# Another order for the token mixer's operations and its seams to the feed-forward passes, on five engines

### What does this kernel compute?

```python
def _ffn(x, w_gate, w_up, w_down):      # fp4_linear rounds x and w to FP4 in blocks of 16
    gate = fp4_linear(x, w_gate)
    y = fp4_linear(x, w_up)
    return fp4_linear(jax.nn.silu(gate) * y, w_down)

def _mixer(x, time_decay, time_mix_k, time_mix_v, time_mix_r, Wk, Wv, Wr, Wo, ln_g, ln_b):
    x = _layernorm(x, ln_g, ln_b)
    last_x = jnp.pad(x[:, :-1], ((0, 0), (1, 0), (0, 0)))
    k = (x * time_mix_k + last_x * (1.0 - time_mix_k)) @ Wk.T
    v = (x * time_mix_v + last_x * (1.0 - time_mix_v)) @ Wv.T
    r = (x * time_mix_r + last_x * (1.0 - time_mix_r)) @ Wr.T
    td = jnp.exp(time_decay)
    # over tokens: den = den * td + exp(k); num = num * td + exp(k) * v
    wkv = _wkv_scan(jnp.exp(k), v, td)  # num / (den + 1e-8)
    return jax.nn.sigmoid(r) * wkv @ Wo.T

x = x + _attention(_layernorm(x), ...)
x = x + _ffn(_layernorm(x), w_gate, w_up, w_down)
x = x + _mixer(_layernorm(x), ...)
x = x + _ffn(_layernorm(x), w_gate, w_up, w_down)
```

### What does the change do?

No operation is added or taken away; their order on the engines differs. The value projection of half 0, the residual of half 0 and the gate mix of half 0 move one step later than their fellows, the mixer's loop has 15 steps instead of 14, and the places in `between` and `early` are others. Cut here are the same kind of moves in ScalarE's and GpSimd's `between`, ScalarE's `early`, and the points of the feed-forward steps at which `between` is called.

```diff
@@ -439,44 +440,35 @@
     if layer == 0:
         pass
     else:
-        if (s, place) == (9, 2):
+        if (s, place) == (9, 6):
             once(rstd, 0)
-        if (s, place) == (9, 5):
+        if (s, place) == (9, 8):
             once(shift, 0)
-        if (s, place) == (9, 10):
+        if (s, place) == (11, 3):
             once(rstd, 1)
-        if (s, place) == (10, 6):
+        if (s, place) == (12, 0):
             once(shift, 1)
-        if (s, place) == (11, 10):
             once(scale, -4)
-        if (s, place) == (12, 3):
+        if (s, place) == (12, 6):
             once(divide, -4)
             once(rstd, 2)
             once(shift, 2)
+        if (s, place) == (12, 7):
             once(scale, -3)
-        if (s, place) == (12, 4):
             once(divide, -3)
             once(scale_back, -4)
             once(rstd, 3)
             once(shift, 3)
+        if (s, place) == (12, 9):
             once(scale, -2)
+        if (s, place) == (13, 0):
             once(divide, -2)
             once(scale_back, -3)
             once(rstd, 4)
             once(shift, 4)
-        if (s, place) == (12, 9):
             once(scale, -1)
+        if (s, place) == (13, 9):
             once(divide, -1)
-            once(scale_back, -2)
-        if (s, place) == (13, 4):
-            once(rstd, 5)
-            once(shift, 5)
-            once(scale, 0)
-            once(divide, 0)
-            once(scale_back, -1)
-            once(rstd, 6)
-            once(shift, 6)
-            once(scale, 1)
 return step, early
         @block.gpsimd
...
@@ gpsimd: token mixer @@
-for s in range(NCH + 6):
-    once(first_column, s - 3)
+for s in range(NCH + 7):
+    residual(s - 7, 0)
+    early(s, 0)
     once(shift, s - 2)
+    mix_value(s - 4, 0)
+    weigh_value(s - 5, 0)
+    early(s, 3)
+    once(rstd, s - 1)
+    first_column(s - 3)
     ratio(s - 5, 0)
-    early(s, 2)
+    early(s, 6)
     ratio(s - 5, 1)
-    early(s, 3)
+    early(s, 7)
+    weigh_value(s - 4, 1)
+    early(s, 8)
     residual(s - 6, 1)
-    early(s, 4)
-    weigh_value(s - 4, 1)
-    early(s, 5)
+    early(s, 9)
     mix_value(s - 3, 1)
-    early(s, 6)
-    mix_value(s - 3, 0)
-    once(rstd, s - 1)
-    residual(s - 6, 0)
-    early(s, 9)
-    weigh_value(s - 4, 0)
-    early(s, 10)
 for s in range(NT + 11):
     ffn(s)
...
@@ scalar: token mixer @@
-for s in range(NCH + 6):
-    once(last_column, s - 4, 1)
-    once(value_parts, s - 4, 1)
-    once(value_parts, s - 4, 0)
+for s in range(NCH + 7):
+    value_parts(s - 4, 1)
+    value_parts(s - 4, 0)
+    once(normalise, s - 3, 1)
+    copy_out(s - 6, 1)
+    early(s, 3)
+    copy_value(s - 5, 0)
     once(normalise, s - 3, 0)
-    copy_value(s - 5, 0)
-    copy_out(s - 6, 1)
-    early(s, 5)
-    once(normalise, s - 3, 1)
+    copy_out(s - 6, 0)
+    early(s, 6)
+    exp_key(s - 4, 1)
     exp_key(s - 4, 0)
-    copy_out(s - 6, 0)
-    early(s, 8)
-    exp_key(s - 4, 1)
+    once(old, s - 3, 2, 1)
+    once(old, s - 3, 0, 1)
     exp_gate(s - 4, 0)
-    once(old, s - 3, 0, 1)
+    once(last_column, s - 3, 1)
     gate_plus_one(s - 4, 0)
     exp_gate(s - 4, 1)
+    once(old, s - 3, 2, 0)
+    gate_plus_one(s - 4, 1)
     once(old, s - 3, 0, 0)
-    gate_plus_one(s - 4, 1)
-    early(s, 15)
-    once(old, s - 3, 2, 1)
+    early(s, 17)
+    once(last_column, s - 3, 0)
     copy_value(s - 4, 1)
-    once(last_column, s - 3, 0)
-    once(old, s - 3, 2, 0)
 for s in range(NT + 11):
     ffn(s)
...
@@ -1404,33 +1394,25 @@
 def between(s, place):
-    if (s, place) == (36, 4):
+    if (s, place) == (37, 0):
         once(turn, 0, 1)
+    if (s, place) == (38, 0):
         once(turn, 0, 0)
-    if (s, place) == (39, 4):
-        once(project, 0, 0, 1)
-        once(project, 0, 0, 0)
-        once(project, 0, 2, 0)
-        once(turn, 1, 1)
-        once(project, 0, 2, 1)
-        once(turn, 1, 0)
-        once(project, 0, 1, 1)
-        once(project, 0, 1, 0)
 for s in range(NT + 11):
     ffn(s, between)
 ffn, early = ffn_pe(pe, 1)
-for s in range(NCH + 6):
+for s in range(NCH + 7):
+    project(s - 5, 1, 0)
     project_out(s - 6, 1)
     project_out(s - 6, 0)
-    once(project, s - 4, 0, 1)
-    once(project, s - 4, 0, 0)
-    once(project, s - 4, 2, 0)
+    project(s - 4, 0, 1)
+    project(s - 4, 0, 0)
     once(turn, s - 3, 1)
-    once(project, s - 4, 2, 1)
+    project(s - 4, 2, 0)
+    project(s - 4, 2, 1)
     once(turn, s - 3, 0)
-    once(project, s - 4, 1, 1)
-    once(project, s - 4, 1, 0)
+    project(s - 4, 1, 1)
 for s in range(NT + 11):
     ffn(s)
...
@@ -1601,15 +1582,19 @@
         if (s, place) == (41, 3):
             once(low, -4)
     else:
-        if (s, place) == (8, 5):
+        if (s, place) == (7, 6):
             once(stats, 0)
+        if (s, place) == (8, 6):
             once(mean, 0)
-        if (s, place) == (8, 11):
             once(stats, 1)
-        if (s, place) == (9, 12):
+        if (s, place) == (10, 0):
             once(mean, 1)
-        if (s, place) == (11, 1):
+        if (s, place) == (11, 3):
             once(maxima, -4)
+        if (s, place) == (12, 2):
+            once(inverse, -4)
+            once(stats, 2)
+            once(mean, 2)
 return step, early
         @block.vector
@@ -1858,56 +1843,53 @@
 def between(s, place):
-    if (s, place) == (31, 1):
+    if (s, place) == (32, 5):
         once(gather, 0)
-    if (s, place) == (35, 0):
+    if (s, place) == (32, 6):
         once(moments, 0)
-    if (s, place) == (35, 1):
+    if (s, place) == (34, 9):
         once(gather, 1)
-    if (s, place) == (35, 9):
+    if (s, place) == (36, 0):
         once(moments, 1)
-    if (s, place) == (38, 7):
+    if (s, place) == (37, 0):
         once(gather, 2)
+    if (s, place) == (38, 6):
+        once(moments, 2)
     if (s, place) == (39, 6):
-        once(moments, 2)
         once(gather, 3)
+    if (s, place) == (40, 0):
+        once(moments, 3)
+    if (s, place) == (40, 6):
+        once(mix, 0, 2, 1)
         once(mix, 0, 0, 1)
-    if (s, place) == (40, 0):
         once(mix, 0, 0, 0)
         once(mix, 0, 2, 0)
-        once(mix, 0, 2, 1)
+        once(scan_den, 0, 1)
         once(scan_den, 0, 0)
-        once(scan_den, 0, 1)
-        once(moments, 3)
-        once(denominator, 0, 0)
-    if (s, place) == (40, 6):
         once(gather, 4)
-        once(denominator, 0, 1)
-        once(inverse, 0, 0)
-        once(mix, 1, 0, 1)
 for s in range(NT + 11):
     ffn(s, between)
 ffn, early = ffn_dve(dve, 1)
-for s in range(NCH + 6):
+for s in range(NCH + 7):
+    once(mix, s - 4, 2, 0)
+    early(s, 0)
+    once(scan_den, s - 4, 1)
     scan_num(s - 5, 0)
+    early(s, 2)
     once(scan_den, s - 4, 0)
-    early(s, 1)
+    early(s, 3)
+    once(gather, s)
+    denominator(s - 4, 0)
     scan_num(s - 5, 1)
-    once(scan_den, s - 4, 1)
-    once(moments, s - 1)
-    once(denominator, s - 4, 0)
-    early(s, 5)
-    once(gather, s)
-    once(denominator, s - 4, 1)
-    once(inverse, s - 4, 0)
+    early(s, 6)
+    inverse(s - 4, 0)
+    once(moments, s)
+    denominator(s - 4, 1)
+    once(mix, s - 3, 2, 1)
     once(mix, s - 3, 0, 1)
     once(mix, s - 3, 0, 0)
-    once(mix, s - 3, 2, 0)
-    early(s, 11)
-    once(mix, s - 3, 2, 1)
-    early(s, 12)
-    once(inverse, s - 4, 1)
+    inverse(s - 4, 1)
 for s in range(NT + 11):
     ffn(s)
```

More of the change, by code:

```diff
@@ L429, in step @@
                 once(scale_back, s - 9)
+                between(s, 0)
                 once(rstd, s - 2)
@@ L692, in between @@
             def between(s, place):
-                if (s, place) == (36, 4):
+                if (s, place) == (36, 3):
                     once(rstd, 0)
+                if (s, place) == (37, 0):
+                    once(shift, 0)
                 if (s, place) == (37, 4):
-                    once(shift, 0)
-                if (s, place) == (38, 3):
                     once(rstd, 1)
-                if (s, place) == (38, 4):
-                    once(first_column, 0)
+                    once(shift, 1)
             for s in range(NT + 11):
@@ L786, in step @@
                 silu(s - 6)
+                between(s, 2)
                 once(magnitude, s - 7)
@@ L804, in early @@
                 else:
-                    if (s, place) == (10, 15):
+                    if (s, place) == (10, 17):
                         once(normalise, 0)
-                    if (s, place) == (11, 5):
+                    if (s, place) == (12, 6):
                         once(normalise, 1)
-                    if (s, place) == (12, 8):
                         once(magnitude, -4)
@@ L815, in early @@
                         once(magnitude, -2)
-                    if (s, place) == (13, 5):
+                    if (s, place) == (13, 3):
                         once(normalise, 4)
@@ L1018, in between @@
             def between(s, place):
-                if (s, place) == (37, 3):
+                if (s, place) == (37, 2):
+                    once(normalise, 0, 1)
```

(15 more changed lines are left out.)

### Where does the old version spend its time?

One profiled execution on the slowest core, in us unless ns is written; L12 is line 12 of the kernel. 1 busy time (PEld: TensorE's weight loads), 2 busy tenths in 40 slices (PEclk: granted clock), 3 DMA queues, 4 the chain that ended last, 5 costly groups with the idle time before them and its releaser, 6 DMA issues. The chain is left out here.

```text
span 960.3 us, 21543 instructions
## 1 busy us (share of the span) xinstructions
PE 887.2 (92%) x7942; PEld 726.2 (76%) x7942; DVE 824.4 (86%) x1402; ACT 541.3 (56%) x900; POOL 560.9 (58%) x755
## 2 busy tenths in 40 slices
PE   3799999999999887999999998989968899999998
PEld 2678788888888766988888884445536789898987
DVE  5578787777777769999999988999986999999986
ACT  3477767766776654444444357776824444545442
POOL 4435654431111157777777664687978777777753
PEclk9999999999999989999999999999999999999999
DMA  9200000000000000000000000000000000000001
GB/s 284 76 2 2 2 2 3 2 2 2 2 2 2 2 1 1 1 1 1 1 1 1 1 1 1 0 1 0 1 0 1 7 23 18 23 17 23 18 23 34
DMA packets 14630, 14.16 MB, mean 15 GB/s; under 512 B 2498, under 2 KB 14272, under 8 KB 14528
## 3 DMA queue, kind: packets, MB, share of 16 engines
q1 hardware_dynamic: 14528, 12.79, 4.4%
HBM read 8.59 MB, written 4.19 MB: 13 GB/s over the span
## 5 line engine op out<-in xcount | busy, mean ns | idle before, releaser
L258 PE MATMUL psum<-guT_hi,f_hi 128*128 128x512 f32 (+1 forms) x384 | 156.0, 406 | 13.1 <-DVE f_lo L1457 11.9
L409 POOL TENSOR_TENSOR f_y<-f_in,f_inv 128x960 f32<-128x960 f32 (+2 forms) x72 | 118.6, 1648 | 64.8 <-DVE f_inv L1497 64.8
L259 PE MATMUL psum<-guT_lo,f_hi 128*128 128x512 f32 (+1 forms) x384 | 145.7, 379 | 0.0
L260 PE MATMUL psum<-guT_hi,f_lo 128*128 128x512 f32 (+1 forms) x384 | 145.1, 378 | 0.0
L417 POOL TENSOR_TENSOR f_q<-f_q,f_s 128x960 f32<-128x960 f32 (+2 forms) x72 | 118.8, 1650 | 5.3 <-DVE f_q L1513 5.3
L762 ACT ACTIVATE f_hi<-psum 128x1024 fp32r<-128x1024 f32 x56 | 57.6, 1029 | 87.4 <-PE psum L1085 87.3
L740 ACT ACTIVATE f_in<-xres,f_small 128x256 f32<-128x256 f32 x64 | 38.6, 604 | 109.5 <-POOL f_small L393 109.5
L1692 DVE TENSOR_REDUCE a_max<-psum 128x4 f32<-128x512 f32 x128 | 84.7, 684 | 17.9 <-PE psum L1264 17.9
L258 PEld LDWEIGHTS psum<-guT_hi,f_hi 128*128 128x128 f32 x384 | 72.8, 190 | 35.1 <-DVE f_lo L1457 22.1
L891 ACT ACTIVATE a_E<-a_E 128x512 f32<-128x512 f32 x128 | 77.1, 627 | 38.8 <-DVE a_E L1701 38.3
L521 POOL TENSOR_SCALAR a_small<-a_small 128x1 f32<-128x1 f32 x32 | 7.1, 222 | 150.0 <-DVE a_small L1669 149.9
(11 more groups left out here) (212 smaller groups left out, 2599.3 us busy)
## 6 DMA issues: line engine op xcount, KB each, us to landing
xres<-in_L_attn_a_x_dram SPq DMA_DIRECT2D x8, 512.0 KB, 6.3
out_dram<-xres SPq DMA_DIRECT2D x32, 128.0 KB, 1.7
dn_nat<-in_L_ffn_w_down_dram SPq DMA_DIRECT2D x1, 704.0 KB, 10.0
gu_nat<-in_L_ffn_w_gate_dram SPq DMA_DIRECT2D x1, 640.0 KB, 7.3
gu_nat<-in_L_ffn_w_up_dram SPq DMA_DIRECT2D x1, 640.0 KB, 8.3
aq_nat<-in_L_attn_a_Wq_dram SPq DMA_DIRECT2D x1, 256.0 KB, 3.7
ak_nat<-in_L_attn_a_Wk_dram SPq DMA_DIRECT2D x1, 256.0 KB, 4.0
av_nat<-in_L_attn_a_Wv_dram SPq DMA_DIRECT2D x1, 256.0 KB, 4.5
```

The costliest lines, as they stand in the source:

```text
L258: pe.matmul(dst, lhs[0], rhs[0], start=first, stop=False)
L259: pe.matmul(dst, lhs[0], rhs[1], start=False, stop=False)
L260: return pe.matmul(dst, lhs[1], rhs[0], start=False, stop=last)
L409: pool.tensor_tensor(blocks(f_y[g % 2][:, c]), blocks(f_in[g % 2][:, c]), per_block(f_inv[:, b], b.stop - b.start), ALU.mult).then_inc(F[" ...
```

### How long did it take before?

| | |
|---|---|
| median of three runs | 961.6 us (960.38 to 962.26) |
| the profiled execution | 962.15 us, its span 960.3 us |
| TensorE busy | 887.2 us (92%) |
| VectorE busy | 824.4 us (86%) |
| GpSimd busy | 560.9 us (58%) |
| ScalarE busy | 541.3 us (56%) |

### What happened to the run time?

The edit hardly moved the run time (-0.49%).

The kernel after takes 958.74 us (median of nine runs, 955.94 to 961.71) against 962.11 us for before in the same runs; the ratio is 0.9951, 95% interval 0.9935 to 0.9967. The quotient of the two medians alone is 0.9965, inside that interval. It is faster by 0.3 to 0.7 per cent. The profiled execution took 957.71 us, its span is 955.9 us, so between the two profiles lie 4.4 us.

A forecast was written before the change was run, and what follows sets the result against it. VectorE was taken to bound the mixer. From 961.6 us, 5 us of scan waits won back over eight chunks and 1 us charged for both seams gave 957.6 us, range 950 to 965; faster 0.58, same 0.14, slower 0.28.

The forecast's parts named there:

- The bound: Mixer, roughly 580 to 726 us: VectorE busy for all of 660 to 670 us; only hidden waits, gaps and seams can move time.
- The mechanism: Mixer scans on VectorE and GpSimd's m_w seem to take turns: a scan alone 1.16 us, beside m_w 2.23.
- The size per chunk: Mixer: four scans lose 1.1 us a chunk; pulling them apart returns 0.6 us, 5 us over eight chunks.
- The key mixes: Mixer: they come before the last reciprocal, so its 3.34 us cover key projection and exponential.
- The entry: Seam into the mixer: first projections leave the feed-forward's last steps; 1 us charged for both seams together.
- The feared 7 us of empty VectorE: Seams: extra pipeline stage and later first chunk empty VectorE about 7 us more, scans save 3: 965.6 us; slower 0.28.
- The exit: Feed-forward division and normalisation between the last two ratios: last projection later, feed-forward sooner; 1 us charged for both seams.

### Why the prediction came out right, and where its steps were off

The main cause: in the kernel before, nearly every chunk of the mixer had one scan on VectorE standing still for about a microsecond while GpSimd formed a product (m_w, the numerator times the reciprocal) of two on-chip tensors. A scan that takes 1.2 us alone stood 1.9 to 2.2. The new order puts statistics and a denominator between the two scans, so the product ends beside work that does not hold it up or get held. The old kernel with only one wait added, which keeps that product back until both numerator scans are done, took 958.14 against 963.39 us (ratio 0.9954), as fast as the change (0.9951); the new kernel with only the second numerator scan put back took 962.65 us (1.0008). The old kernel with VectorE's order alone changed took 960.46 us (0.9971): its scans were as short, but VectorE idled 3.2 us over seven chunks, against 0.4 in the new kernel. So the moves on the other engines have a part, in feeding VectorE's new order.

- The time. The prediction gave 957.6 us and a faster kernel; 958.74 was measured, against 962.11 for before. Its balance was 5 us won inside the mixer and 1 lost at its two seams, the entry from the first feed-forward pass and the exit to the second. In the profiles the mixer won 6.35, the entry won 1.8, the exit lost about 2.1, and the new kernel's execution was 1.7 us behind before any of the change began. That the sum came so near is partly luck, and the stated range of 950 to 965 us held the old time as well.
- The bound. The prediction took VectorE as the limit of the mixer although it was already busy 10.00 of 10 us, and looked for the gain inside busy time. That held: with the same instructions, sixteen scans went from 23.2 to 20.2 us. A busy share of 100% did not mean that the engine worked all the time.
- The mechanism. The prediction said that scan and product seem to take turns. It holds: in the old kernel with the added wait no scan from 611 to 680 us took more than 1.3 us, and where the product was let in between, the scan took 2.2. The Trainium skill, page "SBUF — State Buffer", section "SBUF: two separate sides", says that a VectorE operation with two inputs in on-chip memory and a GpSimd operation that reads it hold a shared port pair by turns, each for its whole instruction. The traces agree with that page: in the old kernel a scan of 2.23 us was issued at 671.30, the product in progress ended at 672.45, and 1.08 us later the scan was done. The reciprocal, with one input, took 3.32 to 3.35 us, with GpSimd at work beside it and, at 589.79 us in the new kernel, nearly without.
- The size per chunk. 0.6 us were forecast as won back; 0.91 a period were measured. The prediction held back half of its own estimated loss of 1.1 us without a row that asked for it.
- The key mixes. The prediction counted as new that they come before the last reciprocal, which then covers key projection and exponential. That step was misread: all four mixes stood before that reciprocal already. VectorE's 0.9 us of waiting for the exponential came in the two chunks in which TensorE ran its key matmuls at the lower clock (below), and it is gone in the new kernel.
- The entry. It was feared to cost time, as the first projections now come after the feed-forward's last steps. It won time instead: from a mark in the first feed-forward pass to the mixer's first reciprocal it takes 85.72 us in the old kernel and 83.91 in the new, and the variants with the old and the new entry repeat these to 0.05 us. The feared 7 us of empty VectorE did not come; from 560 to 590 us it idled 5.6 us in the old and 4.4 in the new. Which of the entry's moves won the time was not tested.
- The exit. One microsecond was charged to both seams; the exit alone, with the second pass behind it, took about 2.1. In the new kernel GpSimd does a feed-forward division and a normalisation between the last two products, and VectorE three small operations between the last two numerator scans. The prediction had the last projection later and the feed-forward sooner. Counted from the last chunk's first reciprocal, the projection starts 2.8 us later, but the first gate matmul 3.2 us later too. With these operations moved behind the last product and the last scan, TensorE's last projection starts 1.9 us earlier, and 1.1 us of that is left at the end of the span. The time was 0.9930 of the old kernel's (0.9911 to 0.9949); that this beats the change is likely, not settled.

### What carries over to other kernels?

When an engine is busy all the time, compare each kind of instruction's longest duration with its shortest before calling the engine full: two lengths of one shape can be a wait that no idle column shows. Put work that can run beside GpSimd behind the VectorE instruction that releases a GpSimd operation, or hold that operation back until no scan stands next in line; a wait on the engine that has time was worth half a per cent here. When an engine's order changes, look at what then waits for the engines that kept theirs. At the last chunk, what is placed between two operations of the closing chain can delay what stands behind them. To size a seam, count from a mark ahead of every move: two executions here were 1.7 us apart before the change began.

### What did the runs show of the hardware that was not expected?

TensorE's clock took part in the old kernel's mixer. In the timeline of the old kernel, the same eight key matmuls of two successive chunks:

```profile
612.24 5.40 PE L1379 MATMUL psum<-m_mix,bkT 128*128 128x512 f32 x8 [2.38 <-DVE m_mix L1807]
...
629.93 3.70 PE L1379 MATMUL psum<-m_mix,bkT 128*128 128x512 f32 x8 [1.09 <-DVE m_mix L1807]
```

and the stretch of the first of them, in the old and in the new kernel (the last three columns are granted clock, DMA share, GB/s):

```profile
610.00:620.00 10.00, 7.76 (x17) 3.56 (x18) 9.56 (x8) 4.04 (x9) 4.79 (x9) 0.83 0.00 0
```

```profile
610.00:620.00 10.00, 9.16 (x29) 4.73 (x28) 10.00 (x11) 6.88 (x13) 7.63 (x10) 1.00 0.00 0
```

After 2.38 us of idling the key matmuls took 5.40 us, at a granted clock of 0.83 in the mean of the stretch and 0.69 from 612.2 to 617.7 us; after 1.09 us of idling they took 3.70, at 1.00 from 629.9 to 633.7 us. The exponential then came late, the m_den scan started 0.44 us late, the product m_w went ahead of it, and the scan stood 2.04 us. In the new kernel the clock is 1.00 in every stretch of 10 us from 600 to 700 us.

This is not the main cause. In chunks of the old kernel with the clock at 1.00 a scan stood just as long (2.22 us at 636.63, 2.23 at 671.30). The clock changed which scan was held, and its own cost on VectorE in this trace was 0.44 us of idling in each of two chunks. With VectorE's order alone changed, the clock was 1.00 in every 10 us from 600 to 710 us, and that execution still took 961.63 us.

Over whole executions the clock matters to both. The old kernel took 962.2 us (median of 15) where the mean granted clock was at least 0.984, and 966.0 (of 10) at 0.980 or less; with the added wait it was 957.3 (of 7) and 960.3 (of 3).

At the exit TensorE idled 7.45 us in the old kernel and 8.76 in the new, and its last projection took 5.72 us at a granted clock of 0.64 and 6.73 us at 0.55. One chunk earlier, at 707.54 us of the old kernel, 16 matmuls of the same shapes took 3.69 us at 1.00. So up to one of the 2.1 us lost there is the projection's own length.
